# A second self attention with its value projection, key narrowing and score order moved

## The diff under test

Cross attention (with softmax): the query matmuls of unit m + 2, four calls, are issued one after each of jobs 1 to 4 of unit m, not all behind its eight jobs.

```diff
+            def query(m, g, c):
...
                 for m in range(T // 512):
                     for job in range(8 * m, 8 * (m + 1)):
                         peak(job)
-                    if m + 2 < T // 512:
-                        queries(m + 2)
+                        x = job - 8 * m
+                        if m + 2 < T // 512 and 1 <= x <= DC * DC:
+                            query(m + 2, (x - 1) // DC, (x - 1) % DC)
```

```diff
-                for x in range(2):
-                    pool.tensor_scalar(k_narrow[:, x, c - DC, m * 512:(m + 1) * 512], whole[:, i % 2, :],
-                                       parity[:, x:x + 1], None, ALU.mult).then_inc(narrow_done, 1)
+                else:
+                    pool.tensor_scalar(k_narrow[:, 0, c - DC, m * 512:(m + 1) * 512], now, parity[:, 0:1], None,
+                                       ALU.mult).then_inc(narrow_done, 1)
...
+            def narrow_odd(i):
+                c, m = plan[i]
+                act.wait_ge(whole_done, i + 1)
+                act.activation(k_narrow[:, 1, c - DC, m * 512:(m + 1) * 512], whole[:, i % WHOLES, :], ACT.Identity,
+                               scale=parity[:, 1:2]).then_inc(odd_done, 1)
...
-            for t in range(NT):
-                if t >= 2:
-                    pe.wait_ge(v_copied, t - 1)
-                for r in range(DC):
-                    done = pe.matmul(v_ps[:, t % 2, 0:D], core.xT[:, r, t * P:(t + 1) * P],
-                                     w[:, r, 2 * D:3 * D], start=(r == 0), stop=(r == DC - 1))
-                done.then_inc(v_done, 1)
```

```diff
+    work_at[-1].insert(PEAKS + 2, (TURN, 0))
...
+        BEFORE, EARLY = 10, 2
+        V_FROM = AHEAD - NT * DC
...
+        @block.gpsimd
+        def _(pool):
+            pool.memset(ones_row[:], 1.0).then_inc(cleared, 1)
+            pool.wait_ge(cleared, 1)
+            pool.memset(values[:], 0.0).then_inc(cleared, 1)
+            pool.wait_ge(cleared, 2)
+            pool.memset(values[:, :, :, HD16:HD16 + 1], 1.0).then_inc(cleared, 1)
+            pool.wait_ge(cleared, 3)
+            pool.memset(k[HL:HL + 2, :, :, :].bitcast(F32), 1.0).then_inc(ones_done, 1)
...
+            def project_value(t, c):
+                if c == 0 and t >= RING:
+                    pe.wait_ge(v_copied, t - RING + 1)
+                row = score_ps[:, t % RING, 0:D]
+                pe.matmul(row, core.xT[:, c, t * P:(t + 1) * P], given.w[:, c, :], start=(c == 0), stop=False)
+                if c == DC - 1:
+                    pe.matmul(row, ones_row[:], given.bias[:], start=False, stop=True).then_inc(v_done, 1)
+
+            def keep_running(times):
+
+                for _ in range(times):
+                    pe.matmul(sums_ps[:], q_narrow[:, 0, 0:P], q_narrow[:, 0, 0:512], start=True,
+                              stop=True).then_inc(rested, 1)
+
+            m = 0
             for item in work_at[-1]:
                 share(item)
+                if item[0] != PEAK:
+                    continue
+                if m == V_FROM:
+                    pe.wait_ge(given.loaded, 32)
+                    pe.wait_ge(cleared, 1)
+                if m >= V_FROM:
+                    project_value((m - V_FROM) // DC, (m - V_FROM) % DC)
+                m += 1
+            keep_running(BEFORE)
+            pe.wait_ge(v_copied, NT)
+            pe.wait_ge(ones_done, 1)
             for t in range(STEPS):
                 items = work_at[t]
-                for r in range(QUAD):
+                early = t < EARLY
+                for r in range(QUAD - 1):
                     score(t, r)
+                    if early:
+                        keep_running(1)
                 for item in items[0:2]:
                     share(item)
+                    if early:
+                        keep_running(1)
+                score(t, QUAD - 1)
+                if t == 1:
+                    pe.wait_ge(rested, BEFORE + EARLY * (QUAD + 1))
                 if t:
                     value(t - 1)
...
-            dve.memset(k[HL:HL + 2, :, :, :].bitcast(F32), 1.0).then_inc(ones_done, 1)
```

More of the change, by code:

```diff
@@ L505, in _ @@
                 done.then_inc(v_done, 1)
-            def queries(m):
-                for g in range(DC):
-                    n = DC * m + g
+            def query(m, g, c):
+                n = DC * m + g
+                if c == 0:
                     if n < 2:
@@ L515, in queries @@
                         pe.wait_ge(q_copied, n - 3)
+                done = pe.matmul(banks[:, n % 4, :], w["q"][:, c, g * P:(g + 1) * P],
+                                 core.xT[:, c, m * 512:(m + 1) * 512], start=(c == 0), stop=(c == DC - 1))
+                if c == DC - 1:
+                    done.then_inc(q_done, 1)
+            def queries(m):
+                for g in range(DC):
                     for c in range(DC):
-                        done = pe.matmul(banks[:, n % 4, :], w["q"][:, c, g * P:(g + 1) * P],
-                                         core.xT[:, c, m * 512:(m + 1) * 512], start=(c == 0), stop=(c == DC - 1))
-                    done.then_inc(q_done, 1)
+                        query(m, g, c)
             def peak(job):
@@ L1648, with quad_attention @@
 QUAD = 4
-def quad_attention(nc, core, name, q_dram, k_dram, values, q_narrow, k_narrow, out):
+def quad_attention(nc, core, name, q_dram, k_dram, given, values, q_narrow, k_narrow, out):
     W1 = HD16 + 1
@@ L1681, in quad_attention @@
         work_at[-1 if m < AHEAD else (m - AHEAD) // 2].append((PEAK, g, s, x, pair))
+    work_at[-1].insert(PEAKS + 2, (TURN, 0))
     for g in range(GROUPS):
-        work_at[PER * (g - 1) + PER - (AHEAD - PEAKS) // 2 if g else -1].append((TURN, g))
+        if g:
+            work_at[PER * (g - 1) + PER - (AHEAD - PEAKS) // 2].append((TURN, g))
         work_at[min(PER * (g + 1) + 2, STEPS)].append((FOLD, g))
@@ L1710, in quad_attention @@
         sums_copied, rsum_done = st.sem("sums_copied"), st.sem("rsum_done")
+        rested = st.sem("rested")
+        ones_row = st.sb("ones_row", [1, P])
+        cleared, v_done, v_copied = st.sem("cleared"), st.sem("v_done"), st.sem("v_copied")
         block = st.block()
         LOADS = 8
+        BEFORE, EARLY = 10, 2
+        V_FROM = AHEAD - NT * DC
         @block.sync
@@ L1791, in value @@
                 done.then_inc(value_done, 1)
-            pe.wait_ge(ones_done, 1)
+            def project_value(t, c):
[3 more added lines that the diff above has]
+                pe.matmul(row, core.xT[:, c, t * P:(t + 1) * P], given.w[:, c, :], start=(c == 0), stop=False)
+                if c == DC - 1:
+                    pe.matmul(row, ones_row[:], given.bias[:], start=False, stop=True).then_inc(v_done, 1)
[4 more added lines that the diff above has]
+            m = 0
             for item in work_at[-1]:
                 share(item)
+                if item[0] != PEAK:
[9 more added lines that the diff above has]
+            pe.wait_ge(ones_done, 1)
             for t in range(STEPS):
                 items = work_at[t]
-                for r in range(QUAD):
+                early = t < EARLY
+                for r in range(QUAD - 1):
                     score(t, r)
+                    if early:
+                        keep_running(1)
                 for item in items[0:2]:
                     share(item)
+                    if early:
[3 more added lines that the diff above has]
+                    pe.wait_ge(rested, BEFORE + EARLY * (QUAD + 1))
                 if t:
@@ L1816, in copy @@
                 act.activation(sums[:, part % HALVES, :], sums_ps[:], ACT.Copy).then_inc(sums_copied, 1)
+            act.wait_ge(cleared, 3)
+            for t in range(NT):
+                b, c = t // BT, t % BT
+                act.wait_ge(v_done, t + 1)
+                act.activation(values[:, b * H16:(b + 1) * H16, c, 0:HD16],
+                               score_ps[:, t % RING, 0:D].rearrange("p (h w) -> p h w", w=HD16),
+                               ACT.Copy).then_inc(v_copied, 1)
             for t in range(STEPS):
@@ L1935, in __init__, with begin @@
         self.w_qkv, self.b_qkv = w_qkv, b_qkv
-        self.w, self.bias = stage.sb("w", [P, DC, 3 * D]), stage.sb("bias", [P, 3 * D // P])
-        self.v_bias = stage.sb("v_bias", [P, D])
+        self.w, self.bias = stage.sb("w", [P, DC, 2 * D]), stage.sb("bias", [P, 3 * D // P])
         self.loaded = stage.sem("loaded")
     def begin(self, sp):
-        sp.dma_start(self.w[:], chunked(self.w_qkv)).then_inc(self.loaded, 16)
+        sp.dma_start(self.w[:], chunked(self.w_qkv)[:, :, 0:2 * D]).then_inc(self.loaded, 16)
         sp.dma_start(self.bias[:], column(self.b_qkv, 3 * D // P)).then_inc(self.loaded, 16)
-        sp.dma_start(self.v_bias[:], across(self.b_qkv[2 * D:3 * D], D)).then_inc(self.loaded, 16)
+class ValueLoads:
+    def __init__(self, stage, w_qkv, b_qkv):
+        self.w_qkv, self.b_qkv = w_qkv, b_qkv
```

(69 more changed lines are left out.)

## The program it belongs to

```python
# L1_ffn, its attention half: x is (2, 1024, 256), H = 16 heads of 16
h = _layernorm(x, ln1_g, ln1_b)
qkv = h @ w_qkv + b_qkv
q, k, v = jnp.split(qkv, 3, axis=-1)          # then reshaped to (B, S, H, DK)
scores = jnp.einsum('bqhd,bkhd->bhqk', q, k) / np.sqrt(DK)
attn = jax.nn.softmax(scores, axis=-1)
o = jnp.einsum('bhqk,bkhd->bqhd', attn, v).reshape(B, S, D)
x = x + o @ w_o + b_o
# L1_xattn, L3_xattn: the same form with 77 keys from ctx; L2_xattn has no softmax
```

## Where the time went without the edit

| | before |
|---|---|
| median of 3 runs | 2685.7 us (2677.44 to 2688.1) |
| profiled execution, its own time | 2695.88 us |
| span of that profile | 2694.1 us |
| PE (TensorE matmul) busy | 2201.1 us, 82% |
| DVE (VectorE) busy | 1298.8 us, 48% |
| ACT (ScalarE) busy | 1087.3 us, 40% |
| POOL (GpSimd) busy | 651.7 us, 24% |
| the maxima's reductions (L1840, 256) | 300.1 us |
| the exponentials (L1824, 512) | 266.4 us |

### Its profile

The page is one execution under the profiler, slowest core; times in us unless marked ns, Lnnn a source line. Parts: engine busy times, 40 slices in busy tenths (PEclk is TensorE's granted clock), DMA queues, the critical chain, the costliest instruction groups (busy, mean ns, idle before and its releaser), DMA issues. The chain is left out here.

```text
span 2694.1 us, 36343 instructions
## 1 busy us (share of the span) xinstructions
PE 2201.1 (82%) x12198; PEld 1304.1 (48%) x12199; DVE 1298.8 (48%) x2560; ACT 1087.3 (40%) x2189; POOL 651.7 (24%) x569
## 2 busy tenths in 40 slices
PE   5899999953948766999998399994976999767786
PEld 2333333242933431333333299994345999633454
DVE  5655555165154557578871600004452350164785
ACT  3434444420314511566666244442532444325111
POOL 1238888911520050000000022220001222110011
PEclk9899999985977885699999699997887999978898
DMA  2000000022610053223420665652036666400000
GB/s 64 5 1 13 13 10 13 25 67 91 203 59 1 20 148 40 32 32 45 51 33 1 190 214 195 199 191 89 1 118 233 198 201 203 138 13 1 0 1 32
DMA packets 141630, 214.34 MB, mean 80 GB/s; under 512 B 39600, under 2 KB 97644, under 8 KB 141500
## 3 DMA queue, kind: packets, MB, share of 16 engines
q1 hardware_dynamic: 131228, 186.10, 25.3%
q0 software_dynamic: 9696, 26.49, 2.6%
q10 hardware_dynamic: 576, 0.07, 0.0%
HBM read 182.00 MB, written 30.15 MB: 79 GB/s over the span
## 5 line engine op out<-in xcount | busy, mean ns | idle before, releaser
L1840 DVE TENSOR_REDUCE heads_part_max<-heads_shared_ps 128x2 f32<-128x1024 f32 x256 | 300.1, 1220 | 93.5 <-PE heads_shared_ps L1757 93.5
L1824 ACT ACTIVATE heads_probs<-heads_score_ps 128x512 f32<-128x512 f32 x512 | 266.4, 603 | 194.4 <-PE heads_score_ps L1779 194.4
L2873 PE MATMUL experts_up_ps<-experts_rowT,experts_w 128*128 128x128 f32 x2864 | 342.9, 279 | 0.0
L2873 PEld LDWEIGHTS experts_up_ps<-experts_rowT,experts_w 128*128 128x128 f32 x2864 | 334.9, 195 | 0.2
L3033 DVE TENSOR_TENSOR experts_y<-experts_down_ps,experts_b_now 128x256 f32<-128x256 f32 x78 | 33.1, 425 | 499.5 <-PE experts_down_ps L2883 499.3
L1354 POOL TENSOR_TENSOR core_xT<-core_xT,heads_probs 128x1024 f32<-128x1024 f32 (+1 forms) x112 | 264.4, 2360 | 24.0 <-ACT heads_probs L1527 10.5
L2941 ACT ACTIVATE experts_hT<-experts_up_ps,experts_b_now 128x128 f32<-128x128 f32 x624 | 222.8, 367 | 49.0 <-PE experts_up_ps L2873 11.8
L1566 DVE TENSOR_REDUCE heads_part_max<-heads_shared_ps 128x1 f32<-128x512 f32 x256 | 164.5, 686 | 146.7 <-PE heads_shared_ps L1396 146.5
L1779 PE MATMUL heads_score_ps<-heads_q,heads_k 66*128 66x512 f32 x512 | 199.4, 478 | 29.2 <-ACT heads_probs L1824 24.9
L2822 POOL DMA_INDIRECT y_dram<-experts_y,experts_index x101 | 99.4, 984 | 456.3 <-DVE experts_y L3033 412.0
L1527 ACT ACTIVATE heads_probs<-heads_score_ps 128x1024 f32<-128x1024 f32 x128 | 131.0, 1023 | 177.8 <-PE heads_score_ps L1423 177.8
(11 more groups left out here) (557 smaller groups left out, 3242.7 us busy)
## 6 DMA issues: line engine op xcount, KB each, us to landing
experts_w<-in_L_ffn_W SPq DMA_DIRECT2D x39, 1024.0 KB, 5.2
experts_w<-in_L_ffn_w SPq DMA_DIRECT2D x39, 1024.0 KB, 5.0
experts_w<-in_L_ffn_W SPq DMA_DIRECT2D x23, 512.0 KB, 4.0
experts_w<-y_dram SPq DMA_DIRECT2D x20, 512.0 KB, 4.7
experts_b_now<-in_L_ffn_b SPq DMA_DIRECT2D x78, 128.0 KB, 2.9
heads_q<-l_queries SPq DMA_DIRECT2D x32, 256.0 KB, 11.9
heads_k<-l_keys SPq DMA_DIRECT2D x32, 256.0 KB, 13.6
l1f_w<-in_L_ffn_W SPq DMA_DIRECT2D x8, 1024.0 KB, 10.6
```

The source lines that it names most:

```text
L1824: act.activation(probs[:, t % SLOTS_OF_PROBS, r, :], score_ps[:, i % RING, :], ACT.Exp, scale=SC).then_inc(exp_done, 1)
L1840: dve.tensor_reduce(part_max[:, g % 2, 2 * pair:2 * pair + 2, s, x], two, AX.X, ALU.max).then_inc(shared_read, 1)
L2873: done = pe.matmul(up_ps[:, f % 4, 0:SLOT], w1_sb[:, u, c, f * P:(f + 1) * P], rowT[:, u % 2, c, :], start=(c == 0), stop=(c == DC - 1))
```

## Forecast, written ahead of the run

The second self attention was taken as bound differently stage by stage: GpSimd in the key projection, VectorE's reductions the coming steady-state limit. Terms 23 + 7 + 3 + 10 + 38 + 7 = 88 us gave about 2600 us, range 2570 to 2642 us.

## On the chip

New time over old: 0.9844, so faster.

The changed kernel took 2644.05 us (median of 4 runs, 2634.61 to 2650.32) against 2686.9 us (4 runs): a ratio of 0.9844, with a 95% interval of 0.9804 to 0.9883. It is faster by 42.9 us, a little under half of the 88 us that were forecast, and the time lies 2 us outside the forecast range.

The account below looks back on a forecast made before the run.

Parts of the forecast that it names:

- Projection: Second self attention's projection: key tiles end about 9 us earlier at TensorE's pace, values about 14 us behind leave; 23 us together.
- Memset on another engine and maxima turned earlier: Stage after the projection: VectorE's 6.88 us memset goes to GpSimd, 7 us; maxima turned six jobs earlier, about 3 us.
- Values between the maxima and the clock: Maxima of the second self attention: values return between them, denser work raises the clock sooner; 10 us net gain.
- The prediction named the danger: Maxima with values: at the granted 0.50 clock the values would cost up to 20 us.
- the good case: Maxima with values: at full clock the values fit the gaps of TensorE, busy 0.60 us of each 1.13 us job.
- The other half of the term: Slow stretch at 0.50, holding up to 21 us: denser work should raise the clock sooner.
- A step's fourth score issued behind its two jobs: Steady state: two jobs fill ScalarE's wait; step 2.93 to 2.6 us, 0.35 us over 110 steps, 38 us.
- Query matmuls of the cross attentions spread among their reductions: Two cross attentions, two units each: four query matmuls cost 3.8 us per unit; half hides, 7 us.

## Looking back

### Why the prediction was half right

The direction was right. The forecast of 88 us was 45 us too large: 24 of them come from the values and the clock, 17 from the order of scores.

In what follows a job is one part of the row maxima (matmuls by TensorE, one reduction by VectorE), 40 of which run ahead of the first score; a step is four scores with what goes with them, 128 in all.

**Projection, -23 us forecast for the keys shared by two engines (9) and the values leaving the stage (14): right.** It went from 59.1 to 36.9 us, -22.2. With the value projection alone put back it took 51.1 us, so the keys brought 8.0 us and the values 14.2.

**Memset on another engine and maxima turned earlier, -10 us forecast: right in mechanism, a little small.** With the value projection alone put back in its old stage, the stretch from the start of the attention stage to its first score took 49.1 us against 58.5 before, -9.4. In it stand ten filler matmuls of 3.9 us ahead of the first score, which the kernel before did not have; memset and turn brought 13.3 us. In the full change this gain is hidden by the next item.

**Values between the maxima and the clock, -10 us net forecast: wrong, and the largest miss.** The step said that denser work would raise the clock, so that the values fit the gaps that TensorE has between the maxima. The prediction named the danger, up to 20 us at 0.50, and then took the good case for the likely one. The clock did not rise. TensorE was busy without a gap from 983 us (70.00 of the 70 us to 1053) and was granted 0.50 until about 1058 us, when ten full-array matmuls had run ahead of the first score. At 0.50 a job with its share of the values takes 2.21 us, where VectorE alone had needed 1.13 us; 32 of them made the stretch to the first score 34.8 us longer than without the values.

The 20 us of the danger, too, were too few. An estimate from the timeline says why: the value chunks alone cost 32 times 0.54 + 1.15 - 1.13 us, 18 us, and the 16 bias matmuls of 1.04 us each, which the prediction's working does not name, another 17 us. With twenty of those full-array matmuls put ahead of the values as well, a job took 1.21 us for as long as the clock was 1.00, so at full clock the values do nearly fit, as was forecast; then the clock fell without an idle gap and a job took 2.21 us again.

The other half of the term, up to 21 us by a shorter slow stretch of the steps, did come: with the order of scores undone, the 128 steps took 389.3 us against 410.2 before, -20.9. That it came is luck as far as the reason goes: the prediction gave denser work as the reason, and the dense mix of maxima and values did not raise the clock; the added full-array matmuls did. With them taken out the kernel took 2670.9 us, 27 us more, and the clock came up at about 1146 us. So the term was +34.8 - 20.9 = +14 us, not -10.

The Trainium skill, "TensorE: Matmul & The Clock Gate", section "Part 1: The HAM clock gate", states that the throttled state is the default and that activity releases it. The trace agrees for the ten fillers (0.50 before them, 1.00 behind), and not for this mix of 32-row maxima and 256-column fp32 value matmuls, busy for 70 us at 0.50; the measurement decides.

**A step's fourth score issued behind its two jobs, -38 us forecast: right in mechanism, nearly twice too large.** Undone alone, it cost 20.1 us in the times and 20.6 in the trace. The forecast took VectorE's 2.36 us for the two reductions of a step as the new limit and 2.6 us as the mean step (and 0.35 us as the gain of a step, where 2.93 - 2.6 is 0.33). TensorE's own matmuls fill 2.65 us of even the plainest step (0.90 for three scores, 0.32 for two jobs, 0.43 for the fourth score, 1.00 for the values). Some plain steps take 2.84 us, their two jobs taking 0.53 us from start to start, and the mean step, 368.7 / 128, is 2.88 us. I had looked at the wait that goes away and at the next engine, and not added up the engine that issues everything.

**Query matmuls of the cross attentions spread among their reductions, -7 us forecast: too large.** The two stretches shrank by 0.6 and 3.6 us. From first to last reduction the maxima went from 35.1 to 33.6 us in the first and from 33.0 to 28.8 us in the last, so the queries did hide in part; in the first, 0.9 us of it was given back later in the stage; why was not tried.

**The main cause of the measured outcome.** The change gains 22.2 us in the projection, 20.6 us by the order of scores, 20.9 us by a clock that is up 66 us sooner, because of the fillers, 9.4 us by memset and turn less the ten fillers, and 4.2 us in the cross attentions. It pays 34.8 us back because the value matmuls and their bias stand where TensorE is granted 0.50 and make it, not VectorE, the limit of 32 jobs. That is -42.5 us in these stretches of the traces, against -42.9 in the times. Putting the values back where they had been gave 2626.2 us, 17.8 us better than the full change.

### What to carry to other kernels

Work that is to fill an engine's gaps has to be priced at the clock that the rows show for those gaps; a job with 0.53 us of wait in 1.13 us has no room for 1.15 us of matmul at 0.50, while at 1.00 the same job with the same matmul took 1.21 us. A bias as a matmul of one row is not free beside them: 1.04 us each here. Do not forecast that fill-in work will raise the clock because it is dense: here dense small-tile and fp32 work ran 70 us at 0.50, and it rose behind ten full-array bf16 matmuls. When a wait is removed, sum the remaining instructions of the issuing engine start to start before naming another engine as the new limit.

### What the runs showed of the hardware

- The granted clock fell from 1.00 to 0.50 at about 1005 us in the kernel with more fillers, with TensorE busy for 16.00 of 16 us ahead of it and 3.00 of 3 us around it, by the profile. It fell without an idle gap.
- The ordinary steps did raise the clock by themselves, but late: about 69 us after the first score in the kernel before (1055.3 to about 1124), about 89 us after it without fillers (1057.1 to about 1146). What in them does it stays open.
- A matmul with a single row of weights (the bias, 1x256 fp32) took 1.04 us of a pair of jobs at 0.50, a chunk with 128 rows 1.15 us. "TensorE: Matmul & The Clock Gate" of the Trainium skill, section "Why this matters for your kernels", puts it so: "K=32 single mm = same time as K=128; gain is tile concurrency". The trace comes near it, down to one row; 16 such bias matmuls are some 17 us of the 70.7.
